# Normalised x turned by a transposing DMA from fp16 halves, and half-width VectorE pairs made one

**Trace summary.** How to read it: one execution, slowest core, us unless ns; L and a number is a source line. 1 busy time by engine, 2 the same in 40 slices (tenths; PEclk the granted TensorE clock), 3 DMA queues, 4 the chain that set the end, 5 groups by cost and what they waited for, 6 DMA issues and landing times.

```text
span 1162.0 us, 32839 instructions
## 1 busy us (share of the span) xinstructions
PE 1139.4 (98%) x11115; PEld 706.2 (61%) x11115; DVE 1013.8 (87%) x1800; ACT 840.0 (72%) x1586; POOL 831.7 (72%) x933
## 2 busy tenths in 40 slices
PE   7989999999999999999999999999999999999997
PEld 4857656666666656565666666565656666666653
DVE  6666898989989898989899898989898989999895
ACT  3365677777777877777777877777777778777653
POOL 2263677778686877778686877878687777869545
PEclk8889999999999999999999999999999999999999
DMA  9131332323232222323232323223232323232222
GB/s 338 71 91 52 96 109 84 110 81 108 85 105 90 99 95 95 107 83 108 81 108 81 108 86 104 92 98 100 90 107 82 108 81 108 83 108 74 65 74 83
DMA packets 66065, 114.12 MB, mean 98 GB/s; under 512 B 6972, under 2 KB 13144, under 8 KB 66024
## 3 DMA queue, kind: packets, MB, share of 16 engines
q1 hardware_dynamic: 66000, 113.58, 29.3%
q10 hardware_dynamic: 24, 0.01, 0.0%
HBM read 77.90 MB, written 33.55 MB: 96 GB/s over the span
## 4 chain that ended last, share of the span: by engine, by line
PE 94%; issue 2%; POOL 1%; DVE 1%; DMA 1%; SPq 0%; POOLq 0%; ACT 0%; DVEq 0%
PE ps_q L1424 28%; PE ps_o L1494 27%; PE ps_t L1461 11%; PE ps_s L1445 8%; PE ps_v L1478 8%; PE ps_v L1407 5%; PE ps_o L1291 1%; PE ps_t L1375 1%; PE ps_t L1349 1%; PE ps_s L1349 1%; POOL xr L486 1%; PE ps_v L1375 1%; DMA cx<-in_ctx_dram 1%; PE ps_s L1375 0%; PE ps_v L1349 0%
## 5 line engine op out<-in xcount | busy, mean ns | idle before, releaser
L462 POOL TENSOR_TENSOR xr<-xr,bp_row 128x512 f32<-128x512 f32 x128 | 163.2, 1275 | 160.4 <-ACT junk L684 160.4
L1054 DVE TENSOR_REDUCE mx<-ps_s 128x8 f32<-128x512 f32 x256 | 164.9, 686 | 92.1 <-PE ps_s L1445 91.8
L493 POOL TENSOR_TENSOR half_den<-pr 128x512 f32<-128x512 f32 x128 | 164.0, 1281 | 72.0 <-ACT pr L693 48.0
L657 ACT CAST pt_hi<-ps_t 128x512 f16<-128x512 f32 x256 | 137.5, 589 | 90.8 <-PE ps_t L1461 90.8
L669 ACT ACTIVATE q_hi<-ps_q,cur_bq 128x512 f16<-128x512 f32 x126 | 86.6, 687 | 135.7 <-PE ps_q L1424 113.0
L486 POOL TENSOR_TENSOR xr<-y,xr 128x512 f32<-128x512 f32 x128 | 162.8, 1272 | 6.5 <-ACT y L629 6.5
L1074 DVE TENSOR_TENSOR pt_lo<-ps_t,pt_hi 128x512 f16<-128x512 f32 x256 | 163.4, 680 | 0.0
L1046 DVE SCALAR_TENSOR_TENSOR pr<-pr,ps_v 128x512 f32<-128x512 f32 x256 | 163.0, 677 | 0.0
L1066 DVE TENSOR_TENSOR pr<-ps_s,mx 128x512 f32<-128x512 f32 x256 | 162.2, 674 | 0.7 <-PE ps_t L1461 0.7
L693 ACT ACTIVATE pr<-pr,exp_scale 128x1024 f32<-128x1024 f32 x128 | 146.3, 1143 | 17.9 <-DVE pr L1066 17.9
L1461 PE MATMUL ps_t<-ident,pr 128*128 128x128 f32 x1024 | 140.0, 280 | 0.2 <-DVE pr L1046 0.2
(11 more groups left out here) (212 smaller groups left out, 2274.4 us busy)
## 6 DMA issues: line engine op xcount, KB each, us to landing
x_in<-in_x_dram SPq DMA_DIRECT2D x128, 256.0 KB, 2.8
xr<-in_x_dram SPq DMA_DIRECT2D x128, 256.0 KB, 2.9
out_dram<-xr SPq DMA_DIRECT2D x128, 256.0 KB, 2.0
raw<-in_L_xcond_Wss_kv_dram SPq DMA_DIRECT2D x4, 512.0 KB, 5.4
cx<-in_ctx_dram SPq DMA_DIRECT2D x4, 512.0 KB, 8.6
wss_q_raw<-in_L_xcond_Wss_q_dram SPq DMA_DIRECT2D x4, 512.0 KB, 9.7
raw<-in_L_xcond_Wkv_dram SPq DMA_DIRECT2D x2, 1024.0 KB, 11.1
v_all<-v SPq DMA_DIRECT2D x32, 64.0 KB, 2.2
```

Of the source, the lines that this page charges most:

```text
L462: pool.tensor_tensor(xr[:, s, :], xr[:, s, :], bp_row[:, :], ALU.add).then_inc(xr_ready, 1)
L493: pool.tensor_tensor(half_den[:, :, :], pr[:, off % 2, :, 0:LKV // 2], pr[:, off % 2, :, LKV // 2:LKV], ALU.add).then_inc(half_done, 1)
L1054: dve.tensor_reduce(mx[:, HALF * h:HALF * (h + 1)], ps_s[:, h, :].rearrange("p (h l) -> p h l", l=LKV), AX_X, ALU.max)\
```

**Timings so far.**

- time, median of 3 runs: 1159.94 us (1159.33 to 1160.41)
- profiled execution: time, span: 1163.81 us, 1162.0 us
- TensorE busy: 1139.4 us, 98% of the span
- VectorE busy: 1013.8 us, 87%
- ScalarE busy: 840.0 us, 72%
- GpSimd busy: 831.7 us, 72%
- granted TensorE clock, mean: 0.988
- share of TensorE in the chain that ended last: 94%

**Task.**

```python
def _ada_ln(x, c, W_ss, b_ss):
    mu = jnp.mean(x, axis=-1, keepdims=True)
    var = jnp.mean((x - mu) ** 2, axis=-1, keepdims=True)
    h = (x - mu) / jnp.sqrt(var + EPS)
    ss = jax.nn.silu(c) @ W_ss + b_ss
    scale, bias = jnp.split(ss, 2, axis=-1)
    return (1.0 + scale)[:, None, :] * h + bias[:, None, :]

B, Lq, H = x_q.shape            # 16, 1024, 512
Lkv = x_kv.shape[1]             # 64
nh = 16; dh = H // nh
xq = _ada_ln(x_q, t_vec, Wss_q, bss_q)
xkv = _ada_ln(x_kv, t_vec, Wss_kv, bss_kv)
q = (xq @ Wq + bq).reshape(B, Lq, nh, dh)
kv = (xkv @ Wkv + bkv).reshape(B, Lkv, 2, nh, dh)
scores = jnp.einsum('bqhd,bkhd->bhqk', q, kv[:, :, 0]) / jnp.sqrt(jnp.float32(dh))
attn = jax.nn.softmax(scores, axis=-1)
out = jnp.einsum('bhqk,bkhd->bqhd', attn, kv[:, :, 1]).reshape(B, Lq, H)
return x_q + (out @ Wp + bp)
```

**Change tried.** From block 8 on, ScalarE makes the fp16 high half of the normalised rows in SBUF and VectorE subtracts it for the low half, also in SBUF. SyncE then issues one transposing DMA a step that writes both halves, turned, where the projection reads them. TensorE's transposes of these blocks, and the copies out of PSUM, fall away; the first eight blocks go the old way. On VectorE the maximum, the shift and the normalisation of the weights, each in two instructions of 512 columns, become one of 1024 columns each. The orders within the steps of the engines are altered, and SyncE's loop over the batches is written out.

```diff
                 wait(sp, y_ready, upto(b, off))
                 sp.dma_start(out_units[unit(b, off)], xr[:, off % 4, :]).then_inc(stored[off % 4], 16)
 
+            def turn_x(b, off):
+                if not exists(b, off):
+                    return
+                cols = slice(P * (off % 4), P * (off % 4 + 1))
+                if off % 4 == 0:
+                    wait(sp, q_mm, unit(b, off - 4))
+                wait(sp, xh_split, split_upto(b, off))
+                sp.dma_start_transpose(
+                    out=xT[(off // 4) % 2][:, :, :, cols].rearrange("p a k n -> p (a k) n"),
+                    in_=xh16[:, off % 2, :, :].rearrange("p a n -> p (a n)")).then_inc(xT_landed[off % 2], 16)
+
             def step(b, i):
+                load_xr(b, i - 1)
+                load_x(b, i + 12)
+                turn_x(b, i + 8)
                 store(b, i - 4)
-                load_x(b, i + 12)
-                load_xr(b, i - 1)
 
...
             def await_moments(b, off):
 
                 if exists(b, off):
-                    wait(pool, xT_turned, unit(b, off - 1))
+                    if isinstance(b, int) and unit(b, off) < PER + 2:
+                        pool.wait_ge(xT_turned, unit(b, off - 1))
+                    else:
+                        pool.wait_ge(xh_split, split_upto(b, off - 2))
                     wait(pool, ln_step, 2 * nupto(b, off))
 
             def normalise(b, off):
...
                 s = (off // 4) % 2
                 cols = slice(P * (off % 4), P * (off % 4 + 1))
                 wait(act, xT_turned, upto(b, off))
-                if off % 4 == 0:
-                    wait(act, q_mm, unit(b, off - 4))
-                if isinstance(b, int) and unit(b, off) == 0:
+                if unit(b, off) == 0:
                     act.wait_ge(wk_done, KC)
-                act.copy(xT_hi[:, s, :, cols], x_bank(b, off).rearrange("p (k n) -> p k n", k=KC))\
+                act.copy(xT[s][:, 0, :, cols], x_bank(b, off).rearrange("p (k n) -> p k n", k=KC))\
                    .then_inc(xT_hi_done, 1)
+
+            def split_x(b, off):
+                if not exists(b, off):
+                    return
+                if isinstance(b, int) and unit(b, off) == PER:
+                    act.wait_ge(v_mm, KC)
+                    act.wait_ge(k_mm, KC)
+                wait(act, xh_ready, nupto(b, off))
+                wait(act, xT_landed[off % 2], 16 * (turns(b, off) - 1))
+                act.copy(xh16[:, off % 2, 0, :], xh[:, off % 2, :]).then_inc(xh_hi_done, 1)
 
             def turned_o(b, off):
                 if not exists(b, off):
...
                 s = (off // 4) % 2
                 cols = slice(P * (off % 4), P * (off % 4 + 1))
                 wait(dve, xT_hi_done, upto(b, off))
-                if isinstance(b, int) and unit(b, off) == 0:
+                if unit(b, off) == 4:
                     dve.wait_ge(squared, 4)
-                dve.tensor_tensor(xT_lo[:, s, :, cols], x_bank(b, off).rearrange("p (k n) -> p k n", k=KC),
-                                  xT_hi[:, s, :, cols], ALU.subtract).then_inc(xT_done, 1)
+                dve.tensor_tensor(xT[s][:, 1, :, cols], x_bank(b, off).rearrange("p (k n) -> p k n", k=KC),
+                                  xT[s][:, 0, :, cols], ALU.subtract).then_inc(xT_done, 1)
+
+            def split_x(b, off):
+                if not exists(b, off):
+                    return
+                wait(dve, xh_hi_done, split_upto(b, off))
+                dve.tensor_tensor(xh16[:, off % 2, 1, :], xh[:, off % 2, :], xh16[:, off % 2, 0, :], ALU.subtract)\
+                   .then_inc(xh_split, 1)
 
             def turned_o(b, off):
                 if not exists(b, off):
...
 
                 if exists(b, off):
                     wait(dve, den_done, upto(b, off))
-                    wait(dve, norm_done, 2 * unit(b, off))
+                    wait(dve, norm_done, unit(b, off))
                     dve.reciprocal(rden, den[:, :]).then_inc(rden_done, 1)
 
             def normalise_p(b, off):
                 if not exists(b, off):
                     return
                 wait(dve, rden_done, upto(b, off))
-                for h in range(2):
-                    hs = slice(HALF * h, HALF * (h + 1))
-                    dve.scalar_tensor_tensor(out=pr[:, off % 2, hs, :], in0=pr[:, off % 2, hs, :], scalar=P_UNIT,
-                                             in1=rden[:, hs].unsqueeze(2).to_broadcast([P, HALF, LKV]),
-                                             op0=ALU.mult, op1=ALU.mult).then_inc(norm_done, 1)
-
-            def score_max(b, off, h):
+                dve.scalar_tensor_tensor(out=pr[:, off % 2, :, :], in0=pr[:, off % 2, :, :], scalar=P_UNIT,
+                                         in1=rden[:, :].unsqueeze(2).to_broadcast([P, NH, LKV]),
+                                         op0=ALU.mult, op1=ALU.mult).then_inc(norm_done, 1)
+
+            def score_max(b, off):
                 if exists(b, off):
                     wait(dve, s_mm, upto(b, off))
-                    wait(dve, sub_done, 2 * unit(b, off))
-                    dve.tensor_reduce(mx[:, HALF * h:HALF * (h + 1)],
-                                      ps_s[:, h, :].rearrange("p (h l) -> p h l", l=LKV), AX_X, ALU.max)\
-                       .then_inc(mx_done, 1)
-
-            def softmax_shift(b, off, h):
-
-                if not exists(b, off):
-                    return
-                if h == 0:
-                    wait(dve, p_turned, 2 * unit(b, off - 1))
-                hs = slice(HALF * h, HALF * (h + 1))
-                wait(dve, mx_done, 2 * unit(b, off) + h + 1)
-                dve.tensor_tensor(pr[:, off % 2, hs, :], ps_s[:, h, :].rearrange("p (h l) -> p h l", l=LKV),
-                                  mx[:, hs].unsqueeze(2).to_broadcast([P, HALF, LKV]), ALU.subtract)\
-                   .then_inc(sub_done, 1)
+                    wait(dve, sub_done, unit(b, off))
+                    dve.tensor_reduce(mx[:, :], scores, AX_X, ALU.max).then_inc(mx_done, 1)
+
+            def softmax_shift(b, off):
+
+                if not exists(b, off):
+                    return
+                wait(dve, p_turned, 2 * unit(b, off - 1))
+                wait(dve, mx_done, upto(b, off))
+                dve.tensor_tensor(pr[:, off % 2, :, :], scores, mx[:, :].unsqueeze(2).to_broadcast([P, NH, LKV]),
+                                  ALU.subtract).then_inc(sub_done, 1)
 
             def turned_p(b, off, h):
                 if not exists(b, off):
...
                                          in1=q_hi[:, s, m, :], op0=ALU.add, op1=ALU.subtract).then_inc(q_done, 1)
 
             def step(b, i):
-                score_max(b, i, 0)
-                score_max(b, i, 1)
+                split_x(b, i + 8)
+                score_max(b, i)
                 turned_o(b, i - 3)
+                softmax_shift(b, i)
+                turned_p(b, i - 2, 0)
                 weight_sums(b, i - 1)
-                turned_p(b, i - 2, 0)
                 turned_p(b, i - 2, 1)
                 denominators(b, i - 1)
-                softmax_shift(b, i, 0)
-                softmax_shift(b, i, 1)
-                turned_x(b, i + 8)
                 query(b, i + 4)
                 normalise_p(b, i - 1)
 
...
                     pe.wait_ge(c_mod, CT)
                 else:
                     wait(pe, xh_ready, nupto(b, off))
-                if isinstance(b, int) and unit(b, off) < PER:
-                    wait(pe, xT_done, unit(b, off - 1))
-                elif isinstance(b, int) and unit(b, off) == PER:
-                    pe.wait_ge(k32_done, 3)
-                else:
-                    wait(pe, xT_done, unit(b, off))
-                wait(pe, oT_done, upto(b, off - 11))
+                wait(pe, xT_done, unit(b, off - 1))
                 for k in range(KC):
                     last = pe.transpose(x_bank(b, off)[:, P * k:P * (k + 1)], rows[:, P * k:P * (k + 1)], ident[:, :])
                 last.then_inc(xT_turned, 1)
...
                 score(b, i)
                 turn_p(b, i - 2)
                 project(b, i + 4)
-                turn_x(b, i + 8)
                 project_out(b, i - 3)
                 weigh(b, i - 2)
 
```

More of the change, by code:

```diff
@@ L59, in adaln_cross_attention @@
         first_banks = (ps_q, ps_o)
+        scores = ps_s.rearrange("p e (h l) -> p (e h) l", l=LKV)
         rden = ps_v[:, 1, 0:NH]
@@ L146, in adaln_cross_attention @@
             raw = sb("raw", [P, 6, KC * H], F32, scratch)
-        xT_hi = sb("xT_hi", [P, 2, KC, 512], F16)
+        xT_even = sb("xT_even", [P, 2, KC, 512], F16)
         wv_hi_all = sb("wv_hi", [P, KC, H], F32R)
-        xT_lo = sb("xT_lo", [P, 2, KC, 512], F16)
+        xT_odd = sb("xT_odd", [P, 2, KC, 512], F16)
         wv_lo_all = sb("wv_lo", [P, KC, H], F32R)
@@ L154, in adaln_cross_attention @@
         q_lo = sb("q_lo", [P, 2, KC, 512], F16)
-        ctx_hi = sb("ctx_hi", [P, 2, KC, 512], F32R)
```

(83 more changed lines are left out.)

**Estimate beforehand.** TensorE was taken to bind before and after, its floor becoming 7.65 us a step. From 1160 us, 72 us of transposes came off and 15 us of waits went back: 1103 us, range 1084 to 1160 us.

**Effect.** The edit saved 3.7% of the run time.

| | before | after |
|---|---|---|
| time, median | 1160.08 us (1159.33 to 1160.41, 4 runs) | 1116.98 us (1115.09 to 1120.58, 4 runs) |
| ratio | | 0.9633 (95% interval 0.9607 to 0.9659) |
| profiled execution: time, span | 1163.81, 1162.0 us | 1120.58, 1118.8 us |
| granted TensorE clock, mean | 0.988 | 0.985 |

The account below looks back on a forecast made before the run.

Parts of the forecast that it names:

- The fear that SyncE's single queue blocks the transposition: SyncE's queue: transposing DMA outlasts a step or blocks loads/stores; at 8.6 us each, about 1200 us; slower given 0.19.

**Why the forecast of 1103 us had the right direction and main mechanism, and was 14 us too low.**

The main cause of the 43 us (1160.1 to 1117.0 us) is that TensorE paced the kernel and lost its four transposes of x in each of 120 steps. That part was forecast, and the runs show it: a step fell from 8.21 to 7.77 us, and leaving out three of the four transposes (what they turned is then stale), with no DMA and nothing else changed, took the kernel from 1160.3 to 1121.4 us, 0.33 us a step. Those three and the fourth at the same price are the 0.44 us of a step.

The step that failed is the size of the saving. The forecast took 0.60 us a step, the time that the four transposes cover in the profile, and 72 us in all. They cost TensorE 0.44 us, from their first start to the start of the next matmul, and 52.5 us in all. The difference is the end of the last transpose, which the profile draws beneath the next matmuls. The price was to be read before the change: TensorE's row of the transposes stands at 704.32 us and the next one at 704.76 us, and steps 120 to 123 of the old kernel, which have no block to turn, last 7.77 us instead of 8.21 us. The forecast also read the step as 66 / 8 = 8.25 us where it was 8.21 us, which is of no weight. In the trace of the kernel after, the twelve matmuls of 512 columns take 2.59 us from start to start, 216 ns each, though one is shown with 379 ns, an end that the profile models. By the Trainium skill, page "TensorE: Matmul & The Clock Gate", section "Single matmul latency", a lone bf16 matmul of N columns lasts (398 + N) / 2.4 ns at the full clock, 379 ns for 512. By the Trainium skill, the same page, section "Wait — 56ns, not 53.3ns?", matmuls back to back start N / 2.4 + 2.5 ns apart, 216 ns for 512. The spacing in the trace agrees with the second.

The forecast gave 15 us back to waits, from the merged shift and normalisation releasing their readers later and from GpSimd's load. The amount that came back was 9.4 us, but none of it in that way: each steady step is 7.77 us and has no wait of TensorE. That the two amounts are of one size is luck. The forecast saving was 19.5 us too high and the allowance for waits 5.6 us too high, which hid that much of the first error and left 14 us.

The 9.4 us were lost at two places. In the first projection of blocks turned by DMA it was 8.7 us: SyncE issued the transposition of block 11 at 134.9 us, 8.5 us after the data was ready, behind twelve other DMAs in its list. TensorE waited 5.57 us and then ran at the clock's lower level, 1.2 GHz, for some 5 us. With that one transposition moved ahead of those DMAs, and nothing else, the stall was gone (step 4: 7.77 us instead of 16.46 us), the stretch from the first scores to the last was 7.6 us shorter, and the median was 1112.5 us against 1117.0 us. The other 0.75 us went in the last three steps, which have no block to turn (6.57 us each instead of 6.32 us). The merged instructions are not the reason there: with the pairs cut again in the changed kernel these steps last 6.70 us, and with the merging alone in the old kernel 6.25 us. That leaves the altered orders in the engines' lists, which no run changed back. The fear that SyncE's single queue blocks the transposition was therefore right in kind, but for one block of 120; in the steady state a transposition lands in 3.3 to 3.7 us, well inside a step.

VectorE was forecast at about 7.1 us a step, by 0.3 to 0.45 us saved through the merging and an unchanged subtraction for x. It is at 7.66 us (65.12 us in 66 us, steps of 7.77 us). The merging saves 0.18 to 0.21 us, half of what was forecast: two instructions shown with 0.68 us each cover 1.27 us, so half of the 0.15 us by which one of 1.20 us is shorter than both was hidden already. The subtraction rose from 0.68 to 1.17 us. Its two inputs lie in SBUF now, and its length goes with what GpSimd does meanwhile:

```profile
118.79 0.69 DVE L1061 TENSOR_TENSOR xh<-xh 128x512 f16<-128x512 f32 x1
119.59 0.77 POOL L483 TENSOR_SCALAR xh<-x_in,neg_mean,rstd 128x512 f32<-128x512 f32 x1 [3.57 <-DVE xh L1061]
```

```profile
303.58 1.29 POOL L523 TENSOR_TENSOR half_den<-pr 128x512 f32<-128x512 f32 x1 [1.85 <-ACT junk L722]
304.02 1.40 DVE L1061 TENSOR_TENSOR xh<-xh 128x512 f16<-128x512 f32 x1
304.95 0.52 POOL L465 TENSOR_SCALAR veps<-row_sq 128x1 f32<-128x1 f32 x1
```

These are rows of the timeline of the kernel after. With GpSimd idle the subtraction takes 0.69 us. Beginning beneath a GpSimd instruction it takes 1.40 us and ends about 0.55 us after that one ends, while GpSimd's next tiny instruction takes 0.52 us where it took 0.19 us before. The same holds in all 103 steps from 200 to 1000 us: the subtraction begins beneath this instruction of GpSimd, which sums halves of the weights, and ends 0.55 us after that one ends (0.545 to 0.554 us). So it lasts from 0.99 to 1.42 us, by how much of GpSimd's instruction is left when it begins. VectorE's instructions that read PSUM, and the sum of the weights with its one input in SBUF (0.67 us), keep their lengths to 0.01 us beside a busy GpSimd. By the Trainium skill, page "SBUF — State Buffer", section "Who interferes with whom", a VectorE instruction with two SBUF inputs contends with a GpSimd instruction that reads SBUF, and one with at most one SBUF input does not, outside the modes that use two ports. These rows agree, though no run here isolated it. This error cost nothing, as VectorE still fits under TensorE's step; it took the slack that a further cut on TensorE would need.

The merging of the pairs, the other half of the change, is worth nothing measurable here. Alone it gave 1163.6 us against 1160.3 us (ratio 1.0016, interval 1.0000 to 1.0032), with 1046.83 us against 1046.84 us from the first scores to the last. Left out, with the transposing DMA kept, the kernel took 1119.7 us, with the same steps of 7.77 us, VectorE busy 65.89 of 66 us, and 1003.95 us against 1003.81 us from the first scores to the last.

**What to carry to other kernels.**

Price work taken out of a saturated TensorE by the distance from its first start to the next instruction's start, not by its busy time, and look for steps of the old kernel that lack it already. When a stage moves to a DMA, walk the issuing engine's list through the start-up: in the steady state a transposition had a step to land, but a single one queued behind twelve others cost 8.7 of 52.5 us, some 5.7 us by the wait and 3.0 us by the lower clock behind it. Where the start-up scatters by some us from run to run, compare the stretch between two fixed instructions of the traces, here the first scores and the last, beside the medians. A VectorE instruction moved from PSUM to two SBUF inputs beside a busy GpSimd is to be costed anew.

**What the hardware showed unexpectedly.**

- A transposing DMA of two 128 x 512 fp16 halves, SBUF to SBUF, occupied SyncE for 1.23 us at issue in the median, against 0.33 to 0.43 us for a plain one of 256 KB, and landed in 3.3 us (even groups) or 3.7 us (odd groups) in the median, at most 5.2 us. By the queue's shares (45.3% of 1118.8 us less 29.3% of 1162.0 us, over 120) one takes 1.39 us of all 16 engines, in (192720 - 66000) / 120 = 1056 packets.
- An fp32 transpose of 128 x 128 in a stream costs TensorE 0.11 us, though it is shown with 0.27 us.
- With the pairs cut again, steps 0.01 us above VectorE's own busy time (7.77 against 7.76 us) ran without any wait of TensorE.
- A VectorE subtraction with both inputs in SBUF, begun beneath a GpSimd instruction that reads SBUF, ended 0.55 us after that one in every one of 103 steps, while GpSimd's instruction kept its 1.29 us.
